# A top-2 expert stage given one DRAM region per expert, its routing and scattering spread over the scan stage ahead of it

## The chip, the cores and the metric

One core of a Trainium2 chip runs the whole program as one launch. The metric is device time in microseconds (us) of that core. The engines are PE (TensorE, matmuls and transposes), DVE (VectorE), ACT (ScalarE), POOL (GpSimd) and SP (SyncE, which here only issues DMAs); they run their own instruction lists and meet at semaphores.

## The reference

Two layers over x of 4 x 512 tokens of width 128. The second layer's scan and its expert stage are what the change touches.

```python
x = x + attention(layernorm(x))              # L0, 16 heads of 8
x = x + ffn_top1(layernorm(x))               # L0, 8 experts, inner width 352
x = x + state_space(layernorm(x))            # L1, 256 channels x 16 states
# L1, two of 8 experts for each token
def _L1_ffn_ref(x, w_router, w_gate, w_up, w_down):
    logits = jnp.einsum('th,eh->te', xf, w_router)
    topw, topi = jax.lax.top_k(jax.nn.softmax(logits, axis=-1), 2)
    topw = topw / jnp.sum(topw, axis=-1, keepdims=True)
    combine = jnp.einsum('tk,tke->te', topw, onehot(topi))
    gate = jax.nn.silu(jnp.einsum('th,eih->eti', xf, w_gate))
    up = jnp.einsum('th,eih->eti', xf, w_up)
    down = jnp.einsum('eti,ehi->eth', gate * up, w_down)
    return jnp.einsum('eth,te->th', down, combine)
# the scan: h = exp(delta*A) * h + delta*x*B ; y = C . h , over 512 steps for each batch
```

## The kernel before

`program` runs four functions one behind the other, each a block of its own: `attention` (tiles named a_), `routed_ffn` with tag f0 and one expert a token, `state_space` (m_), and `routed_ffn` with tag f1 and two experts a token. The profile drops the digit of f0 and f1: both are f_. Between two blocks all engines join. x stays in SBUF (`x_sb`, 16 token tiles of 128) from first to last.

`routed_ffn` has three parts. Routing: layer norm, transposes and logits for four groups of four token tiles, then for all tokens at once the best experts (L803 to L815), a count by matmuls over one-hot rows (L1032, L1035), and on DVE the place of each (token, expert) pair in an order sorted by expert. The inverse of that order is made by more matmuls over one-hot rows (L844 to L851, L1044), which gives `token` and `pair`: for each of NS tiles of 128 places, which token row to fetch and which pair row to write. NS is 23 for f0 and 39 for f1. Then the tile loop, a ring of four: POOL fetches the 128 token rows of a tile with an indirect DMA (`xs`, L986), PE transposes them (L1052), 12 matmuls with the expert's weights make gate and up (L1063), ACT and DVE make `hid`, 6 matmuls make y (L1072), ACT copies it (L958), and POOL scatters it to `pair_y` with a second indirect DMA (L1000). DVE reads the tile's expert number into a register and copies that expert's weights into `w_now` (L890). At the end SP reads `pair_y` back in order (L774), DVE and ACT weigh and add it to x, and SP stores x (L780).

`state_space` has 64 steps, 16 states for each of four batches. Step i: ACT makes `decay` (L1450, two buffers), POOL makes `inflow` (L1332, a ring of 4, from `b_all`, which SP loads, L1208), DVE scans (L1295, `state`, a ring of 3), PE multiplies the state by the output weights (L1519, 16 passes), and either DVE adds the result to x (L1284) or ACT scales it (L1420) and PE adds it up (L1539). The next batch's projections, convolution and norm stand at fixed steps of this loop, by tables: `PE_SIDE` for PE, `side` for ACT and DVE. They all pass through one PSUM bank (`m_misc`), which PE may fill again only when its last user has read it. The lines that set this are

```python
PE_SIDE = {0: [0], 1: [1], 2: [2], 3: [3], 4: [4], 5: [5], 6: [6], 7: [7], 9: [8], 11: [9], 12: [10]}
side = {2: [(tokens_turned,)], 3: [(gate_in, 0)], 4: [(gate_in, 1), (gates,)], 5: [(sizes, 0)],
        6: [(sizes, 1)], 8: [(softs,)], 10: [(convolved, 0)], 12: [(convolved, 1)], 13: [(b_out,)],
        14: [(c_out,)]}
```

## Time and profile before

| | |
|---|---|
| median of 3 runs | 761.63 us (760.0 to 763.03) |
| the profiled execution | 761.93 us, span 760.1 us |
| 0 to 248 us | attention |
| 248 to 354.5 us | f0, one expert a token, 23 tiles |
| 354.5 to 593.6 us | state space, 64 steps |
| 593.9 to 760.1 us | f1, two experts a token, 39 tiles |
| busy | PE 78%, DVE 66%, ACT 50%, POOL 47% |

The span is what the profiler saw between first and last instruction; 1.8 us of the execution lie around it. Since the four blocks follow one another, each is to be read by itself: what it waits for, not what the average says.

### The profile page before, as it was taken

The page shows a single profiled execution, that of the slowest core. Times are in us where ns is not written, and L with a number is a line of the kernel's source. Part 1 is how long each engine was busy: PE and PEld are TensorE (multiplying, and loading weights), DVE is VectorE, ACT ScalarE, POOL GpSimd, SP SyncE. Part 2 cuts the span into 40 slices and gives each one's busy share as a digit, 9 for nine tenths or more (in the row PEclk, how much of TensorE's full clock was granted, in tenths as well). Part 3 has the DMA queues.
Part 4 walks back from the last instruction along what each step waited for, and adds up shares of the span by engine and source line. Part 5 has one row for each costly group of instructions (what it writes and reads, how often), then busy time and mean ns, then how long its engine had stood idle before and what let it go on. Part 6 is the DMA issues. An engine that isn't in the chain of part 4 may idle for free. (4 is left out here: it accounts for less than half of the span.)

```text
span 760.1 us, 12878 instructions
## 1 busy us (share of the span) xinstructions
PE 590.9 (78%) x4469; PEld 448.2 (59%) x4469; DVE 503.6 (66%) x966; ACT 377.4 (50%) x770; POOL 354.9 (47%) x250
## 2 busy tenths in 40 slices
PE   2288999999997539882879989989978636888880
PEld 0145555556554538771367777777867536877770
DVE  7477778687650665444279889889899585544433
ACT  2124665756564214331769768777756303333332
POOL 6204032040000027773098788777784005777771
PEclk9998999999999559996989999999999657999996
DMA  2704013041000531122132231231330350111115
GB/s 89 198 9 165 3 61 110 3 138 33 3 2 1 184 139 39 45 48 67 57 107 61 81 101 42 89 95 42 113 101 12 99 206 29 49 48 45 46 45 177
DMA packets 43876, 56.63 MB, mean 74 GB/s; under 512 B 5104, under 2 KB 31024, under 8 KB 43824
## 3 DMA queue, kind: packets, MB, share of 16 engines
q1 hardware_dynamic: 38976, 46.57, 19.3%
q0 software_dynamic: 4608, 9.19, 4.5%
q8 instruction: 30, 0.49, 0.3%
q14 instruction: 22, 0.18, 0.1%
q10 hardware_dynamic: 240, 0.20, 0.1%
HBM read 35.81 MB, written 7.34 MB: 57 GB/s over the span
## 5 line engine op out<-in xcount | busy, mean ns | idle before, releaser
L1332 POOL TENSOR_TENSOR m_inflow<-m_dx,m_b_all 128x1024 f32<-128x1024 f32 x64 | 152.1, 2402 | 55.6 <-DVE m_state L1295 21.8
L1295 DVE TENSOR_TENSOR_SCAN m_state<-m_decay,m_inflow 128x1024 f32<-128x1024 f32 x64 | 145.3, 2284 | 18.2 <-POOL m_inflow L1332 7.7
L986 POOL DMA_INDIRECT f_xs<-f_tokens,f_token x62 | 66.5, 1072 | 178.5 <-DVE f_token L867 160.3
L1519 PEld LDWEIGHTS m_z<-pack_later_f,m_state 128*128 128x128 f32 x1024 | 125.4, 195 | 39.0 <-issue 25.1
L1519 PE MATMUL m_z<-pack_later_f,m_state 128*128 128x128 f32 x1024 | 128.2, 279 | 11.8 <-DVE x_sb L1284 6.5
L350 DVE TENSOR_REDUCE a_row_max<-a_mx 128x2 f32<-128x256 f32 (+3 forms) x128 | 102.4, 820 | 47.7 <-PE a_mx L635 47.3
L491 ACT ACTIVATE a_probs<-a_st 128x512 f32<-128x512 f32 x160 | 92.0, 596 | 70.6 <-PE a_st L607 68.4
L1450 ACT ACTIVATE m_decay<-m_rate,m_a_neg 128x511 f32<-128x511 f32 x128 | 83.5, 693 | 21.5 <-DVE m_state L1295 21.2
L1000 POOL DMA_INDIRECT f_pair_y<-f_y,f_pair x62 | 69.4, 1119 | 29.8 <-ACT f_y L958 17.3
L633 PE MATMUL a_mx<-a_KA,a_QA 96*128 96x128 bf16 (+3 forms) x256 | 67.5, 317 | 16.9 <-DMA a_QA<-a_parts 12.8
L897 DVE TENSOR_TENSOR f_hid<-f_sg,f_p_u 128x384 f32<-128x384 f32 x62 | 34.4, 554 | 69.5 <-PE f_p_u L1063 69.5
L605 PE MATMUL a_st<-a_QA,a_KA 99*128 99x512 bf16 (+3 forms) x256 | 67.4, 309 | 6.9 <-ACT a_probs L491 6.7
L890 DVE COPY f_w_now<-f_w_all 128x1152 f32 x62 | 47.9, 773 | 23.6 <-issue 17.1
L234 POOL TENSOR_TENSOR a_rest<-a_feat,a_parts 128x512 f32<-128x512 f32 x12 | 14.4, 1200 | 88.7 <-DVE a_parts L340 88.7
L1063 PE MATMUL f_p_g<-f_xsT,f_w_now 128*128 128x128 f32 x372 | 54.9, 286 | 0.0
L635 PE MATMUL a_mx<-pack_first_bf 128*128 128x128 bf16 x256 | 53.8, 229 | 0.0
L1063 PE MATMUL f_p_u<-f_xsT,f_w_now 128*128 128x128 f32 x372 | 53.4, 282 | 0.0
L1072 PE MATMUL f_p_y<-f_w_now,f_hid 128*128 128x128 f32 x372 | 52.6, 277 | 0.9 <-ACT f_y L958 0.9
L946 ACT COPY f_xsT<-f_p_turn 128x128 f32<-128x128 f32 x62 | 16.5, 266 | 72.3 <-PE f_p_turn L1052 72.3
L1063 PEld LDWEIGHTS f_p_g<-f_xsT,f_w_now 128*128 128x128 f32 x372 | 48.4, 198 | 0.6
L607 PE MATMUL a_st<-pack_first_bf 128*128 128x128 bf16 x256 | 48.7, 224 | 0.0
L1063 PEld LDWEIGHTS f_p_u<-f_xsT,f_w_now 128*128 128x128 f32 x372 | 48.5, 199 | 0.0
(208 smaller groups left out, 963.7 us busy)
## 6 DMA issues: line engine op xcount, KB each, us to landing
m_b_all<-m_b_kept SPq DMA_DIRECT2D x64, 256.0 KB, 3.3
f_w_all<-in_f_w SPq DMA_DIRECT2D x16, 576.0 KB, 7.9
a_QA<-a_parts SPq DMA_DIRECT2D x44, 128.0 KB
a_KA<-a_parts SPq DMA_DIRECT2D x44, 128.0 KB
f_back<-f_pair_y SPq DMA_DIRECT2D x12, 256.0 KB, 4.1
f_tokens<-f_xn SPq DMA_DIRECT2D x8, 256.0 KB, 2.3
x_sb<-in_x SPq DMA_DIRECT2D x4, 256.0 KB, 4.2
out<-x_sb SPq DMA_DIRECT2D x4, 256.0 KB, 2.4
```

The lines of the kernel that those rows point to most:

```text
L350: nc.vector.reduce_max(row_max[:, q % 2, r, 2 * p:2 * p + 2], mx[:, m % 2, :, 0:P * (r + 1)], AX_X).then_inc(mx_read, 1)
L491: nc.scalar.activation(dst, src, ACT.Exp).then_inc(exp_done, 1)
L605: mm(out, KA[0:ROWS + 3, b % 2, h, j * P:(j + 1) * P], QA[0:ROWS + 3, b % 2, h, j * P:S], start=True, stop=False)
L633: mm(mx[:, m % 2, a, 0:P * (r + 1)], QA[0:ROWS, b % 2, h, tiles[r]], KA[0:ROWS, b % 2, h, 0:P * (r + 1)], start=True, stop=False)
L635: last = mm(mx[:, m % 2, a, tiles[r]], ident_b[:], mask_q[:], start=False, stop=True)
L986: nc.gpsimd.indirect_dma_start(xs[:, s % RING, :], None, tokens, bass.IndirectOffsetOnAxis(ap=token[:, s:s + 1], axis=0)).then_inc(xs_in[s ...
L1000: nc.gpsimd.indirect_dma_start(pair_y, bass.IndirectOffsetOnAxis(ap=pair[:, s:s + 1], axis=0), y[:, s % RING, :], None).then_inc(y_out[s % ...
L1063: last = mm(to[:, k, c:c + P], w_now[:, r, w0 + c:w0 + c + P], xsT[:, k, :], start=True, stop=True)
L1295: nc.vector.tensor_tensor_scan(state[:, i % 3, :, :].rearrange("p h t -> p (h t)"), decay[:, i % 2, :, :].rearrange("p h t -> p (h t)"), i ...
L1332: nc.gpsimd.tensor_tensor(inflow[:, k, :, :], dx[:, b % 2, :, :], b_all[:, k, :] .rearrange("p (o t) -> p o t", o=1) .broadcast_to([P, HAL ...
L1450: last = nc.scalar.activation(decay[:, i % 2, half, 1:], rate[:, b % 2, half, 1:], ACT.Exp, scale=a_neg[:, half, n:n + 1])
L1519: last = mm(z[:, i % 2, t * P:(t + 1) * P], state[:, i % 3, half, t * P:(t + 1) * P], w_out[:, half, :], start=(half == 0), stop=(half == ...
```

## The change

f1 is taken apart. A new class `Regions` holds its routing state and makes its instructions, and `region_tiles` takes the place of the second `routed_ffn`. f0 stays `routed_ffn`.

- A DRAM tensor `sorted_x` has a region of 2048 rows for each expert, and behind them seven spare tiles. A row is 132 floats: a normalised token, its pair number, three zeros.
- In f0, POOL sets constants and two zeroed tiles (`R.constants`), and SP fills all of `sorted_x` with padding (`R.fill`), nine DMAs of 9.1 MB in all, behind f0's weight loads and ahead of f0's reads of `pair_y`.
- In the state space, SP loads f1's expert weights in batch 1. Batch r of tokens is routed during batch r + 1 of the scan: norm, transposes, logits, choice, count, place, by the table `ROUTES`; the place is its expert's region start plus a running count, so no order over all tokens is needed. POOL then scatters the batch's eight pair tiles into `sorted_x` with indirect DMAs (`SCATTERS`). The convolution, b and c of the next batch move one step back in `PE_SIDE` and `side`.
- The last batch is routed and scattered behind the last step, in the same block.
- In `region_tiles`, DVE works out from the counts each tile's expert and first row. SP reads that row into a register and loads the tile with one plain DMA. POOL copies the pair numbers out of the tile (128x1) and scatters y as before.

```diff
+class Regions:
+    def constants(self, pool):
+        nc.gpsimd.memset(self.pad[:], 0.0).then_inc(self.consts_ready, 1)
...
+        nc.gpsimd.memset(self.rows[:], 0.0).then_inc(self.consts_ready, 1)
...
+    def fill(self, sp):
+        sp.wait_ge(self.consts_ready, 2)
+        for e in range(E):
+            sp.dma_start(self.sorted_x[e * CAP:(e + 1) * CAP, :].rearrange("(k p) d -> p k d", p=P),
+                         self.pad[:, e:e + 1, :].broadcast_to([P, CAP // P, ROW])).then_inc(self.pad_out, 16)
...
+    def scatter(self, pool, b, v):
+        k, t = divmod(v, TT)
...
+        self.nc.gpsimd.indirect_dma_start(self.sorted_x, bass.IndirectOffsetOnAxis(ap=self.pos[:, b, v:v + 1], axis=0),
+                                          self.rows[:, b % 2, k, t, :], None).then_inc(self.rows_out[b % 2], 16)
...
+def region_tiles(nc, x_sb, R, out):
...
+            for s in range(NS):
+                row = sp.value_load(origin[0:1, s:s + 1], min_val=0, max_val=E * CAP + (NS - KT - 1) * P)
+                if s >= RING:
+                    sp.wait_ge(xs_psum, s - RING + 1)
+                    sp.wait_ge(pair_ready, s - RING + 1)
+                sp.dma_start(xs[:, s % RING, :], R.sorted_x[bass.ds(row, P), :]).then_inc(xs_in[s % RING], 16)
...
+            def numbers_of(s):
+                pool.wait_ge(xs_in[s % RING], 16 * (s // RING + 1))
+                nc.gpsimd.tensor_copy(pair[:, s:s + 1], xs[:, s % RING, D:D + 1].bitcast(U32)
+                                      ).then_inc(pair_ready, 1)
...
 def state_space(nc, x_sb, A, C, R):
-        PE_SIDE = {0: [0], 1: [1], 2: [2], 3: [3], 4: [4], 5: [5], 6: [6], 7: [7], 9: [8], 11: [9], 12: [10]}
+        PE_SIDE = {0: [0], 1: [1], 2: [2], 3: [3], 4: [4], 5: [5], 6: [6], 8: [7], 10: [8], 12: [9], 13: [10]}
+        ROUTES = {"stats": (2, 2), "std": (4, 5), "normalise": (5, 5), "turn": (7, 6), "turned": (9, 8), "again": (10, 9),
+                  "logits": (14, 7), "choose": (15, 8), "ranks": (15, 8), "place": (16, 10)}
+        SCATTERS = ([DS + 5 + v for v in range(R.KB)], [DS - 1] * R.KB)
...
+                if DS <= i and i % 2 == 0 and (i - DS) // 2 < E:
+                    R.weights(sp, A, (i - DS) // 2)
...
+            for v in range(R.KB):
+                R.scatter(pool, B - 1, v)
...
-        routed_ffn(nc, x_sb, A, C, "f0", 1)
-        state_space(nc, x_sb, C)
-        routed_ffn(nc, x_sb, A, C, "f1", 2, out)
+        R = Regions(nc, ctx, "f1", 2, C)
+        routed_ffn(nc, x_sb, A, C, "f0", 1, R)
+        state_space(nc, x_sb, A, C, R)
+        region_tiles(nc, x_sb, R, out)
```

In `ROUTES` a pair of numbers is the step, counted from the start of batch r + 1, at which the job stands for tokens of batches 0 and 1, and for those of batch 2. Its tiles are named f1r_.

The first place is the turn from one batch of the scan to the next on DVE. Before, from the step with m_rate on (L1295 is the scan):

```order
L1242 TENSOR_TENSOR m_rate<-m_rate,m_soft 128x1024
L1295 SCALAR_TENSOR_TENSOR m_state<-m_decay,m_inflow 128x1024
L1284 SCALAR_TENSOR_TENSOR x_sb<-m_z,m_c_cols,x_sb 128x128 x4
L1295 SCALAR_TENSOR_TENSOR m_state<-m_decay,m_inflow 128x1024 x6
```

After, from the same step of the scan's batch 1 (L1763 is the scan; left out are the rest of the first round of the choice and its second round):

```order
L1697 TENSOR_TENSOR m_rate<-m_rate,m_soft 128x1024
L1763 SCALAR_TENSOR_TENSOR m_state<-m_decay,m_inflow 128x1024
L1752 SCALAR_TENSOR_TENSOR x_sb<-m_z,m_c_cols,x_sb 128x128 x4
L1763 SCALAR_TENSOR_TENSOR m_state<-m_decay,m_inflow 128x1024 x4
L787 COPY f1r_logits<-m_misc 128x32
L792 TENSOR_REDUCE f1r_top<-f1r_logits 128x4
L793 TENSOR_TENSOR f1r_score<-f1r_logits,f1r_top 128x32
L794 TENSOR_TENSOR f1r_score<-f1r_score,pack_later_f 128x32
L796 TENSOR_REDUCE f1r_best<-f1r_score 128x4
L797 TENSOR_TENSOR f1r_onehot<-f1r_score,f1r_best 128x32
...
L1763 SCALAR_TENSOR_TENSOR m_state<-m_decay,m_inflow 128x1024
L821 TENSOR_TENSOR f1r_place<-m_misc,f1r_base 128x64
```

Before, six scans follow each other over the turn. Now fourteen small instructions stand between the last scan of a batch and the first of the next, and five, of which the row of L821 is the first, between that one and the second.

The second place is step 4 of a batch on ACT, where the gate's function table is loaded. Before:

```order
L1374 COPY m_gate<-m_misc 128x512
L1378 ACT_TABLE_LOAD
L1378 ACTIVATE m_gate<-m_gate 128x1024
L1450 ACT_TABLE_LOAD
L1450 ACTIVATE m_decay<-m_rate,m_a_neg 128x511 x2
```

After, in batches 1 and 2 of the scan:

```order
L1854 COPY m_gate<-m_misc 128x512
L1858 ACT_TABLE_LOAD
L1858 ACTIVATE m_gate<-m_gate 128x1024
L741 ACT_TABLE_LOAD
L741 ACTIVATE f1r_table<-f1r_eps 128x1
L743 ACTIVATE f1r_std<-f1r_mv,f1r_eps 128x4
L1940 ACT_TABLE_LOAD
L1940 ACTIVATE m_decay<-m_rate,m_a_neg 128x511 x2
```

One more table load and two small activations stand ahead of the next `decay`.

The third place is the tile loop of f1 on POOL. Before:

```order
L1000 DMA f_pair_y<-f_y,f_pair 9088x128
L986 DMA f_xs<-f_tokens,f_token 128x128
```

After, the same pair of rows on POOL, and the load's four rows on SP:

```order
L1472 COPY f_pair<-f_xs 128x1
L1482 DMA f1r_pair_y<-f_y,f_pair 6016x128
```

```order
L1330 TENSOR_LOAD f_origin
L1330 ISA x2
L1334 ISA
L1334 DMA f_xs<-f1r_sorted_x 128x132
```

One of two indirect DMAs per tile leaves POOL, and a register load with a plain DMA comes to SP.

## Rows read from the trace of the kernel before

**Rows 1.** Busy time by stretch: PE, PEld, DVE, ACT, POOL, clock, DMA share, GB/s.
```profile
260.00:270.00 10.00, 4.68 (x35) 4.53 (x33) 4.52 (x18) 0.59 (x1) 0.00 (x0) 0.50 1.01 402
...
631.00:744.00 113.00, 92.28 (x741) 86.14 (x741) 53.04 (x82) 41.20 (x118) 84.43 (x78) 0.97 0.16 45
744.00:760.00 16.00, 0.00 (x0) 0.00 (x0) 7.15 (x20) 5.11 (x16) 0.48 (x1) 0.58 0.68 201
...
sum 206.70, PE 190.65 PEld 152.09 DVE 187.39 ACT 149.21 POOL 162.82; mean PE 47.66 PEld 38.02 DVE 46.85 ACT 37.30 POOL 40.70
```

**Rows 2.** The chain that ended last, in f1: start, us, what.
```profile
635.09 1.28 PE f_p_g L1063 x6
...
639.71 0.28 ACT f_y L958
```

**Rows 3.** POOL's groups by shape: busy, mean ns, idle before by releaser.
```profile
L1000 POOL DMA_INDIRECT f_pair_y<-f_y,f_pair x62 | 69.4, 1119 | 29.8 <-ACT f_y L958 17.3 <-issue 12.5
L1323 POOL TENSOR_SCALAR m_taps<-pack_first_f,pack_later_f 128x128 f32<-128x128 f32 x8 | 4.7, 594 | 8.3 <-POOLq L672 8.3
L274 POOL MEMSET a_V<- 128x4096 f32 x1 | 3.5, 3511 | 0.3 <-POOLq L1632 0.3
L1632 POOL MEMSET const-float32-1.0<- 128x1 f32 x1 | 0.1, 98 | 0.0
```

**Rows 4.** Timeline of the tile loops: start, us, engine; f0's first tiles, f1's.
```profile
286.83 0.27 ACT L958 COPY f_y<-f_p_y 128x128 f32<-128x128 f32 x1 [0.40 <-PE f_p_y L1072]
...
291.07 0.27 ACT L958 COPY f_y<-f_p_y 128x128 f32<-128x128 f32 x1 [0.40 <-PE f_p_y L1072]
...
662.38 1.25 POOL L1000 DMA_INDIRECT f_pair_y<-f_y,f_pair  x1 [0.30 <-issue]
...
742.97 0.27 ACT L958 COPY f_y<-f_p_y 128x128 f32<-128x128 f32 x1 [1.09 <-PE f_p_y L1072]
```

**Rows 5.** Timeline of the routing in f0, and of the seam and first norm of f1.
```profile
254.25 1.12 PE L1012 MATMUL f_p_turn<-pack_first_f,f_xn 128*128 128x128 f32 x4 [1.16 <-DVE f_xn L793]
255.16 1.71 PE L1021 MATMUL f_p_rank<-pack_later_f,f_xnT 128*128 128x8 f32 x8
264.17 0.29 DVE L808 TENSOR_TENSOR f_score<-f_logits,f_top 128x128 f32<-128x128 f32 x1
269.59 0.17 DVE L838 CAST f_pos<-f_pos_f 128x16 int32<-128x16 f32 x1
278.86 1.51 DVE L890 COPY f_w_now<-f_w_all 128x1152 f32 x2 [1.06 <-issue]
...
592.88 0.69 DVE L1250 TENSOR_TENSOR x_sb<-m_acc,x_sb 128x512 f32<-128x512 f32 x1
593.95 0.17 DVE L787 MEMSET f_ones<- 128x128 bf16 x1 [0.38 <-PEq L1098]
...
596.65 1.11 DVE L793 TENSOR_SCALAR f_xn<-x_sb,f_mv,f_rstd 128x128 f32<-128x128 f32 x4
```

**Rows 6.** Timeline of the scan: DVE, POOL and ACT around step 5 and a batch's end.
```profile
395.90 1.28 ACT L1450 ACT_TABLE_LOAD   x1
398.58 2.29 DVE L1295 TENSOR_TENSOR_SCAN m_state<-m_decay,m_inflow 128x1024 f32<-128x1024 f32 x1 [2.74 <-issue]
...
472.44 1.21 DVE L1242 TENSOR_TENSOR m_rate<-m_rate,m_soft 128x1024 f32<-128x1024 f32 x1
472.68 5.68 POOL L1332 TENSOR_TENSOR m_inflow<-m_dx,m_b_all 128x1024 f32<-128x1024 f32 x2 [0.85 <-DVE m_state L1295]
485.69 20.92 POOL L1332 TENSOR_TENSOR m_inflow<-m_dx,m_b_all 128x1024 f32<-128x1024 f32 x9 [5.03 <-DMA m_b_all<-m_b_kept]
485.92 4.54 DVE L1295 TENSOR_TENSOR_SCAN m_state<-m_decay,m_inflow 128x1024 f32<-128x1024 f32 x2 [1.03 <-ACT m_decay L1450]
```

**Rows 7.** DMA issues: line, queue, count, KB each, us from issue to landing.
```profile
f_tokens<-f_xn SPq DMA_DIRECT2D x8, 256.0 KB, 2.3
```

**Rows 8.** SP's queue in f0: start, us, issues.
```profile
348.06 2.03 SPq L774 DMA_DIRECT2D f_back<-f_pair_y  x4
```

More of the change, by code:

```diff
@@ L775, in _ @@
                                  .rearrange("(n p) d -> p n d", p=P)).then_inc(back_in[b], 16)
-            if out is not None:
-                stored = sem("stored")
-                for b in range(B):
-                    sp.wait_ge(x_done, b + 1)
-                    sp.dma_start(out[b].rearrange("(n p) d -> p n d", p=P),
-                                 x_sb[:, b * TT:(b + 1) * TT, :]).then_inc(stored, 16)
-                sp.wait_ge(stored, 16 * B)
         @block.vector
@@ L1163, in state_space @@
                 uses += [(*PREPARE[k], b + 1) for k in PE_SIDE.get(n, ())]
+            uses += [(job, 0, r) for job, r in routing(i, PE_ROUTE)]
+        uses += [("turn", 0, B - 1), ("logits", 0, B - 1), ("ranks", 0, B - 1)]
         def by_act(i):
@@ L1193, in emptied @@
                     "x": (xi_ready, HALVES * b + half + 1), "b": (b_copied, b + 1), "c": (c_ready, b + 1),
-                    "delta": (size_ready, HALVES * b + half + 1), "conv": (xc_ready, HALVES * b + half + 1)}[job]
+                    "delta": (size_ready, HALVES * b + half + 1), "conv": (xc_ready, HALVES * b + half + 1),
+                    "turn": (R.xnT_ready, b + 1), "logits": (R.logits_read, b + 1), "ranks": (R.placed, b + 1)}[job]
         block = ctx.enter_context(nc.Block())
@@ L1273, in _, with route @@
             side = {6: [(gated, 0)], 7: [(gated, 1)], 10: [(rates,)]}
+            def route(job, b):
+                if job == "stats":
+                    dve.wait_ge(x_done, b + 1)
+                    R.stats_of(dve, b, x_sb, link)
+                elif job == "normalise":
+                    R.normalise(dve, b, x_sb, link)
+                elif job == "choose":
+                    full("logits", 0, b)
+                    R.choose(dve, b, bank("logits", 0, b), link)
+                else:
+                    full("ranks", 0, b)
+                    R.place(dve, b, bank("ranks", 0, b), link)
             def add(i):
@@ L1301, in _ @@
                         job(b + 1, *args)
+                for job, r in routing(i, ("place",)):
+                    route(job, r)
                 if i >= DVE_LAG and (i - DVE_LAG) % DS in BY_DVE:
@@ L1305, in _ @@
                     residual(b - 1)
+                for job, r in routing(i, ("stats", "normalise", "choose")):
+                    route(job, r)
             for i in range(N_STEPS - DVE_LAG, N_STEPS):
@@ L1309, in _ @@
             residual(B - 1)
+            for job in ("stats", "normalise", "choose", "place"):
+                route(job, B - 1)
         @block.gpsimd
@@ L1339, in _ @@
                     drive(b + 1)
+                for r in range(B - 1):
+                    for v, at in enumerate(SCATTERS[r == B - 2]):
+                        if i == DS * (r + 1) + at:
+                            R.scatter(pool, r, v)
+            for v in range(R.KB):
+                R.scatter(pool, B - 1, v)
         @block.scalar
@@ L1455, in _ @@
                         job(b + 1, *args)
+                for job, r in routing(i, ("std", "turned", "again")):
+                    route(job, r)
                 if i >= ACT_LAG and (i - ACT_LAG) % DS in BY_ACT:
@@ L1460, in _ @@
                     scale(i)
+            for job in ("std", "turned", "again"):
+                route(job, B - 1)
         @block.tensor
@@ L1508, in _, with route @@
                 convolve(half, 0, 0, DC)
+            def route(job, b):
+                out = ready_bank(job, 0, b)
+                {"turn": R.turn, "logits": R.logits_of, "ranks": R.ranks_of}[job](pe, b, out).then_inc(misc_full, 1)
             def outputs_of(i):
@@ L1558, in _ @@
                             convolve(half, b + 1, 2, DC)
+                for job, r in routing(i, PE_ROUTE):
+                    if job not in LATE:
+                        route(job, r)
                 outputs_of(i)
+                for job, r in routing(i, LATE):
+                    route(job, r)
             for i in range(N_STEPS - GATHER_LAG, N_STEPS):
@@ L1562, in _ @@
                     gather(i)
+            for job in PE_ROUTE:
+                route(job, B - 1)
 def program(nc, A, out):
```

373 lines of the change are left out of this document (369 added, 4 removed).

## The prediction, made before the changed kernel was run

> **What bounds the kernel now.** I read the stretches by busy time first, then the chain that ended last, then the waits inside the scan and inside the tile loops. The four blocks run one behind the other, so each is bound by itself. Two of them matter here.
>
> f1 has a front, a tile loop and an end. The front runs from the last add of the scan stage, which ends at 592.88 + 0.69 = 593.57 [rows 5], to the first gate matmul at 635.09 [rows 2]: 41.5 us of a chain of small steps. The tile loop runs from there to the last y, at 742.97 + 0.27 = 743.24 [rows 4]; the first y is ready at 639.99 [rows 2], so a tile takes (743.24 - 639.99) / 38 = 2.717 us. POOL is its bound: its 78 instructions there, two indirect DMAs a tile, are busy 84.4 of 113 us, 1.08 each [rows 1], and with 0.30 of issue ahead of each [rows 4] two make 2.76. How fast the other engines would go is seen in f0, before POOL has fallen behind: y of the first tile comes at 286.83 and of the third at 291.07, every 2.12 us [rows 4].
>
> The scan has no such single bound. In the 206.7 us from the first scan to the end of the last, DVE is busy 187.4, PE 190.7, POOL 162.8 and ACT 149.2 [rows 1]. DVE idles 19.3 us. Part of it is a wait of 2.74 us at step 5, behind ACT's table loads of 1.28 us, part about 1.03 at a batch's end, where POOL also waits 5.03 us for b [rows 6]. Work added to DVE, ACT or PE there is therefore not free.
>
> **The change part by part.** The sum is made against the profiled execution, 761.93 us, which is 0.3 above the median of 761.63; I take them as one.
>
> *1. The front.* From 593.57: the norm of one batch, 3.2, by f1's own first group, which takes from 593.95 to 596.65 + 1.11 = 597.76, 3.8, with two memsets and part of the second group's stats between; transposes 1.12 and logits 1.71 with a copy and the waits between them, 3.6; fourteen operations of the choice on 128x32, which lies between the 0.17 of 128x16 and the 0.29 of 128x128 [rows 5], say 0.22 with the gap, 3.1; counting matmuls 0.8; place 1.0. That is 11.7 us to the places. Eight scatters follow on POOL, which is undisturbed there; with 1.0 us (a little under the mean of 1.12 [rows 3]) and 0.30 of issue, that is 10.3 us. The seam costs 593.95 - 593.57 = 0.4. Eleven operations to the tile origins take 3.5 (three of them on 312 elements, 0.49 each by the 0.12 us per 128 elements that separates the two rows above). The scatters' landing is over by then. SP then needs a register load, for which the nearest row is DVE's 1.06 idle ahead of the first w_now [rows 5], and a landing of about 2.3 [rows 7]. DVE meanwhile has three more operations for the expert list (1.05), six for the pairs' weights with an exponential on ACT among them (1.6), its register load (1.06) and the first w_now (1.51 / 2) [rows 5], 4.5 us, and this ends last: 11.7 + 10.3 + 0.4 + 3.5 + 4.5 = 30.4. The gain is 41.5 - 30.4 = 11 us. Left out are the order over all tokens, its inverse, the token store and the weight load that filled DMA at 402 GB/s [rows 1]; the load moves under the scan.
>
> *2. The tile loop.* One indirect DMA leaves POOL. What comes is a 128x1 copy, between the 0.10 of a 128x1 memset and the 0.59 of a 128x128 tensor_scalar [rows 3], so POOL needs 1.12 + 0.3 + 0.1 to 0.6 + about 0.3, 1.8 to 2.3 a tile. SP needs a register load (about 1.1) and an issue (0.5: four take 2.03 [rows 8]), 1.6, and has four tiles of room. PE and its partners need 2.12. The gain is 38 x (2.717 - p): 22.7 at p = 2.12, 15.8 at 2.3. I take p = 2.25, nearer to f0's undisturbed row, as POOL comes close: 17.7 us.
>
> *3. The scan.* DVE gets, for each of three batches, stats and normalise 2.7 (the norm's 3.2 less the waits), choice 3.1, place 1.0: 6.8, together 20.4. ACT gets at step 4 a table load and two small activations, 1.8 us, where DVE already waits for it, twice; in the last batch, where no other table is due, two table loads and the same, of which about 1 is slack: 5.6 together. And b, c and the convolution stand a step later on PE. POOL's inflow of the next batch starts when b has landed, 485.69, and ends its first at about 488.0, where the scan that needs it follows at once (485.92 + 2.28 = 488.2) [rows 6]. One PE step later is about 2.6 us, of which 0.3 is room: 2.3 at the first turn, while at the other two the choice fills that hole. With nothing absorbed the scan grows by 20.4 + 5.6 + 2.3 = 28.3. The other end is full use of DVE's idle 19.3 us, +1. POOL's 16 scatters inside the loop, 21 us against some 44 idle, cost nothing as long as POOL leads by its ring of four; if not, a scatter is 1.3 us of scan each. SP's eight weight loads are 1.4 us each at 402 GB/s, ahead of b rows with a lead of some 7 us, nothing.
>
> A DVE operation and a POOL operation can also shut each other out. At 472.44 DVE adds m_rate, two SBUF inputs, until 473.65; POOL's two inflows start at 472.68 and take 5.68, which is 2 x 2.35 + 0.97, and 0.97 is exactly what DVE's had left [rows 6]. So POOL stood still until DVE was done. The reverse must then be expected for the two-input operations of choice and place and for normalise: one that comes after an inflow has begun waits up to 2.3 us. In seven places (normalise and place three times, choice in the last batch) that is up to 16 us; where POOL waits for b, at the choice of two batches, nothing. I take 4. Absorbed I take 12 of the 19.3. So +20, with bounds +1 and +44.
>
> The Trainium skill, SBUF — State Buffer, Who interferes with whom, says that the port pair which VectorE shares with GpSimd is an exclusive lock for a whole instruction, taken by VectorE copies in a two-port mode and by two-input operations against GpSimd's reads. With that rule the trace agrees, by the 0.97 us; at its full length in all seven places it would make the sum 768, and without any of it 752.
>
> *4. f0.* POOL's two big memsets (128x1980 and 128x2112), 0.86 ns an element by the row of 4096 [rows 3], 3.5 us together, run while DVE normalises; by the same exclusion they can hold the chain of f0's routing by up to 3.5. The fill of 9.1 MB goes out behind the weight loads, from about 271 on. At the rate of 512-byte rows, 201 GB/s at a share of 0.68, thus 296 at full [rows 1], it takes 31 us; at 256 KB in 2.3 us, 114 GB/s, a store's whole time [rows 7], 80 us, to 351. f0's reads of pair_y are issued at 348.06 [rows 8] on the same queue. Its gathers share the DMA engines meanwhile. I take 3 us in all, between 0 and 12.
>
> Sum: 761.9 - 11 - 17.7 + 20 + 3 = 756.2, said as 756.
>
> **The rivals.**
>
> *A, the scan absorbs most.* ACT has 57 idle us and DVE's holes lie just where the choice stands. Then the scan grows by 5 and the time is 741. Against it: PE and DVE are both above 90% and the jobs on PE share one bank, in order.
>
> *B, slower: the scan absorbs nothing and half of the shut-outs come.* Growth 28.3 + 8 = 36, time 761.9 - 28.7 + 36 + 3 = 772. It decides from a growth of 26, where the gains are used up. For it: the chain DVE to PE to ACT to DVE is closed in every step. Against it: 19.3 us of idle.
>
> *C, slower: the loop stays POOL's.* If w_now's copy (1.51 / 2 = 0.76 us a tile [rows 5]) shuts out POOL's copy and scatter for its whole length, a tile is POOL's 1.8 + 0.76 = 2.56; p = 2.6 gives a gain of 4.4 in place of 17.7, and 769. Against it: today the scatter at 662.38, beside such a copy, takes 1.25 where the mean of all is 1.12 [rows 3, 4], so little is lost. The Trainium skill, in the same section of the same page, has GpSimd's descriptor writes fully blocked during such a copy.
>
> *D, the fill is slow.* At 114 GB/s the reads of pair_y end some 6 us late and the gathers' landing grows past its room of about 2 us; f0 grows by 12, time 765.
>
> *E, the change doesn't do what it says:* the scatter of the last batch stays on the path anyway (counted in 1); if the last batch's 16 scatters ran after the scan, eight of them would add 10.3 us. They are issued behind the last inflow, some 20 us before the places are known, so I give this no chance of its own.
>
> **How the numbers follow.** The forecast has 0.42, with a range of its own of 748 to 764; A 0.20, B 0.14, C 0.14, D 0.10. A measurement here tells changes above 0.5%, 3.8 us: faster is below 757.8, slower above 765.4. The forecast's own range puts two thirds of its 0.42 below 757.8 and most of the rest within. Faster: 0.20 + 0.27 = 0.47. Slower: B, C, a few hundredths of the forecast and of D, 0.31. Same: 0.22. The range reaches from below A, 738, to B, 772.
>
> **What would show it.** The first gate matmul 30 us after the scan's last add; y every 2.25 us in f1's loop, with PE, not POOL, the releaser; POOL's 128x1 copies at 0.1 to 0.3 us; the first scan to the last 20 us longer, with longer waits at step 5 and holes ahead of place; f0's span 3 us longer and its reads of pair_y not late. I am wrong if the scan grows by less than 10 or more than 30, or if the loop stays above 2.4.

## The result, and the profile of the changed kernel

The changed kernel takes 792.92 us (median of 4 runs, 788.61 to 794.54) against 761.21 for the kernel before (4 runs, same chip): a ratio of 1.041, 95% interval 1.036 to 1.045. It is slower, and outside the range of 738 to 772. The profiled execution took 794.54 us with a span of 792.7, against 760.1: 32.6 us more. By stretches, each read from the same event in both traces:

| stretch | before | after | difference | forecast |
|---|---|---|---|---|
| start to f0's first VectorE instruction | 248.1 | 248.4 | +0.3 | 0 |
| f0, to the scan block's first statistics | 106.7 | 116.6 | +9.9 | +3 |
| head of the scan block | 26.0 | 26.2 | +0.2 | 0 |
| scans, first to end of last | 206.7 | 257.7 | +51.0 | +20 |
| last add of the scan block to first gate matmul | 41.5 | 33.1 | -8.4 | -11 |
| from there to the last y | 108.1 | 87.1 | -21.1 | -17.7 |
| last y to the end | 16.9 | 17.6 | +0.7 | 0 |

The last three rows sum to -28.8 for a forecast of -28.7, but that is two misses that cancel: the front gained 2.6 us less and the tile loop 3.4 more than forecast. The scans grew by 51.0 us, two and a half times the 20 they were given. The stretches of the scan loop in the changed kernel's trace (columns: stretch and its length, busy us of PE, PEld, DVE, ACT and POOL, granted clock, DMA share, GB/s), the whole loop first and then its four batches:

```profile
391.21:648.95 257.74, 215.50 (x1298) 169.76 (x1299) 229.61 (x318) 159.50 (x303) 185.31 (x96) 0.91 0.27 86
391.21:447.75 56.54, 51.64 (x308) 39.61 (x309) 46.36 (x51) 41.23 (x78) 43.64 (x22) 0.94 0.28 87
447.75:515.25 67.50, 57.47 (x357) 44.05 (x355) 60.03 (x85) 45.02 (x85) 50.53 (x24) 0.97 0.44 138
515.25:587.73 72.48, 59.22 (x349) 45.09 (x349) 63.01 (x92) 44.71 (x83) 49.12 (x25) 0.90 0.22 66
587.73:648.95 61.22, 47.17 (x287) 41.01 (x288) 60.21 (x93) 28.54 (x58) 42.01 (x26) 0.81 0.17 53
```

Against the loop's row in [rows 1], DVE's busy time rises by 42.2 us, from 187.4 to 229.6, though the forecast counted 20.4 us of work for it; its idle time does not fall but rises, from 19.3 to 28.1. The batches that carry routing are 12 to 19 us longer than before. Where the extra busy time lies is seen at the first batch's choice (DVE's timeline: start, us, instruction, and in brackets the idle time ahead of it with its releaser):

```profile
506.13 0.19 DVE L787 COPY f1r_logits<-m_misc 128x32 f32<-128x32 f32 x1 [2.02 <-PE m_misc L780]
506.48 0.19 DVE L792 TENSOR_REDUCE f1r_top<-f1r_logits 128x4 f32<-128x32 f32 x1 [0.16 <-DVE f1r_logits L787]
506.70 2.37 DVE L793 TENSOR_TENSOR f1r_score<-f1r_logits,f1r_top 128x32 f32<-128x32 f32 x1
509.10 2.28 DVE L794 TENSOR_TENSOR f1r_score<-f1r_score,pack_later_f 128x32 f32<-128x32 f32 x1
511.41 0.19 DVE L796 TENSOR_REDUCE f1r_best<-f1r_score 128x4 f32<-128x32 f32 x1
511.63 2.04 DVE L797 TENSOR_TENSOR f1r_onehot<-f1r_score,f1r_best 128x32 f32<-128x32 f32 x1
513.71 0.18 DVE L798 CAST f1r_onehot_b<-f1r_onehot 128x32 bf16<-128x32 f32 x1
514.24 0.19 DVE L793 TENSOR_TENSOR f1r_score<-f1r_logits,f1r_top 128x32 f32<-128x32 f32 x1
...
518.21 1.94 DVE L825 CAST f1r_pos<-f1r_pos_f 128x8 uint32<-128x8 f32 x1
```

and on POOL meanwhile:

```profile
504.35 9.28 POOL L1806 TENSOR_TENSOR m_inflow<-m_dx,m_b_all 128x1024 f32<-128x1024 f32 x4 [6.11 <-DMA m_b_all<-m_b_kept]
517.68 2.43 POOL L1806 TENSOR_TENSOR m_inflow<-m_dx,m_b_all 128x1024 f32<-128x1024 f32 x1 [4.06 <-DVE m_state L1763]
```

The same instruction, L793, takes 2.37 us at 506.70 and 0.19 at 514.24. POOL's four products end at about 506.7, 509.0, 511.3 and 513.6, and DVE's three long rows end at 509.1, 511.4 and 513.7, each with a product; the maxima between them (L792, L796), with one operand, take 0.19 at any time. A busy row of the profile thus holds waiting. All rows of this kind in the loop (choice 15.1 us, place 5.8, normalise 4.0, by what is over the shortest row of the same instruction) make 25 us.

In f0, the fill is issued from 264.17 on, and the clears stand on POOL ahead of it (timeline again, all engines):

```profile
248.29 1.75 POOL L706 MEMSET f1r_pad<- 128x1980 f32 x1 [81.49 <-POOLq L130]
248.59 1.49 DVE L963 TENSOR_SCALAR f_tile_rows<-pack_later_f 128x23 f32<-128x23 f32 x1
264.17 35.35 SPq L722 DMA_DIRECT2D f1r_sorted_x<-f1r_pad  x8
285.41 0.47 PE L1227 MATMUL f_p_turn<-pack_first_f,f_xs 128*128 128x128 f32 x1 [9.45 <-DMA f_xs<-f_tokens,f_token]
303.60 0.47 PE L1227 MATMUL f_p_turn<-pack_first_f,f_xs 128*128 128x128 f32 x1 [4.24 <-DMA f_xs<-f_tokens,f_token]
```

The f_tile_rows instruction took 0.18 before. PE waits 9.45 us for the first tile's gather, where it waited 4.80 before:

```profile
279.15 0.48 PE L1052 MATMUL f_p_turn<-pack_first_f,f_xs 128*128 128x128 f32 x1 [4.80 <-DMA f_xs<-f_tokens,f_token]
```

In all of f0 its waits for gathers are 21.4 us, for 14.0 before, which is most of the 9.9.

Last the front and the tile loop, which answer to [rows 2, 4]:

```profile
676.12 0.95 POOL L837 DMA_INDIRECT f1r_sorted_x<-f1r_rows,f1r_pos  x1 [0.30 <-issue]
680.02 0.17 DVE L1354 TENSOR_TENSOR f_count<-f1r_base,f1r_first 128x8 f32<-128x8 f32 x1 [13.45 <-PEq L1537]
693.49 0.83 PE L1504 MATMUL f_p_g<-f_xsT,f_w_now 128*128 128x128 f32 x6
695.61 0.83 PE L1504 MATMUL f_p_g<-f_xsT,f_w_now 128*128 128x128 f32 x6
695.72 0.19 POOL L1472 COPY f_pair<-f_xs 128x1 uint32<-128x1 uint32 x1
696.86 0.98 POOL L1482 DMA_INDIRECT f1r_pair_y<-f_y,f_pair  x1 [0.94 <-ACT f_y L1445]
697.73 0.83 PE L1504 MATMUL f_p_g<-f_xsT,f_w_now 128*128 128x128 f32 x6
```

A tile here takes 2.12 us, 2.14 in the mean of all; POOL waits 0.94 for ACT ahead of the scatter (38.0 us in all), so it is no bound any more, and PE is: it is busy 84.4 of the 85 us from 690 to 775.

### The profile page after: what moved, and what is told of

Its sections match the earlier page's. It is cut to its first block and busy times, and to the rows that moved or that the text cites. A ratio compares the mean times of both kernels' runs of the same rounds, so it can differ in the third digit from the quotient of the medians.

```text
span 792.7 us, 13287 instructions
## 1 busy us (share of the span) xinstructions
PE 594.4 (75%) x4439; PEld 453.3 (57%) x4439; DVE 528.5 (67%) x1011; ACT 384.2 (48%) x780; POOL 353.4 (45%) x289
## 5 line engine op out<-in xcount | busy, mean ns | idle before, releaser
L1763 DVE TENSOR_TENSOR_SCAN m_state<-m_decay,m_inflow 128x1024 f32<-128x1024 f32 x64 | 145.6, 2281 | 23.1 <-ACT m_decay L1940 10.3
L2018 PE MATMUL m_z<-pack_later_f,m_state 128*128 128x128 f32 x1024 | 139.3, 294 | 18.2 <-DVE x_sb L1752 10.9
L1482 POOL DMA_INDIRECT f1r_pair_y<-f_y,f_pair x39 | 39.7, 1017 | 40.3 <-ACT f_y L1445 38.0
L635 PEld LDWEIGHTS a_mx<-a_KA,a_QA 96*128 96x128 bf16 x256 | 25.6, 100 | 39.4 <-DMA a_QA<-a_parts 15.8
L1752 DVE SCALAR_TENSOR_TENSOR x_sb<-m_z,m_c_cols,x_sb 128x128 f32<-128x128 f32 x144 | 39.8, 339 | 4.9 <-PE m_z L2018 4.9
L607 PEld LDWEIGHTS a_st<-a_QA,a_KA 99*128 99x128 bf16 x256 | 25.2, 98 | 30.9 <-issue 13.8
L837 POOL DMA_INDIRECT f1r_sorted_x<-f1r_rows,f1r_pos x32 | 31.5, 983 | 22.6 <-DVE f1r_pos L825 15.6
L1161 POOL DMA_INDIRECT f_xs<-f_tokens,f_token x23 | 24.2, 1050 | 35.0 <-DVE f_token L1042 25.0
L1388 DVE COPY f_w_now<-f1r_w_all 128x1152 f32 x39 | 29.7, 761 | 15.0 <-PE f_p_y L1513 14.0
L580 PE MATMUL a_pv<-a_probs,a_V 128*32 128x256 f32 (+3 forms) x512 | 37.8, 436 | 0.7 <-ACT a_probs L493 0.7
L1395 DVE TENSOR_TENSOR f_hid<-f_sg,f_p_u 128x384 f32<-128x384 f32 x39 | 21.6, 555 | 21.7 <-PE f_p_u L1504 21.7
```

Of the source, the lines that this page charges most:

```text
L607: mm(out, KA[0:ROWS + 3, b % 2, h, j * P:(j + 1) * P], QA[0:ROWS + 3, b % 2, h, j * P:S], start=True, stop=False)
L635: mm(mx[:, m % 2, a, 0:P * (r + 1)], QA[0:ROWS, b % 2, h, tiles[r]], KA[0:ROWS, b % 2, h, 0:P * (r + 1)], start=True, stop=False)
L1752: nc.vector.scalar_tensor_tensor(out=xt, in0=z[:, i % 2, t * P:(t + 1) * P], scalar=c_cols[:, b % 2, t, n:n + 1], in1=xt, op0=ALU.mult, op ...
L1763: nc.vector.tensor_tensor_scan(state[:, i % 3, :, :].rearrange("p h t -> p (h t)"), decay[:, i % 2, :, :].rearrange("p h t -> p (h t)"), i ...
L2018: last = mm(z[:, i % 2, t * P:(t + 1) * P], state[:, i % 3, half, t * P:(t + 1) * P], w_out[:, half, :], start=(half == 0), stop=(half == ...
```

## The experiments

Theory L: DVE's routing instructions with two SBUF operands, and its casts and normalise rows, wait for POOL's products of 2.35 us, about 25 us of the 51. Rivals: DVE's plain work and a closed chain (O), the shifted turns on PE (S), POOL's scatters (G), ACT's tables (T). For f0: the fill (F). Times are medians; the ratio is to the kernel before, run beside each on the same chip. "Loop" is from the first scan to the last scan's start; it is 204.5 us before and 255.5 in the changed kernel.

**1. POOL held back beside the routing.** In POOL's loop, ahead of the product:

```
+ HOLDS = [(R.numbered, 25, 2), (R.hot_ready, 33, 2), (R.placed, 34, 1),
+          (R.numbered, 41, 4), (R.hot_ready, 49, 4), (R.placed, 50, 2),
+          (R.numbered, 57, 6), (R.hot_ready, 60, 6), (R.placed, 62, 3)]
+ for job, at, count in HOLDS:
+     if i == at: pool.wait_ge(job, count)
```

> The changed kernel, with GpSimd holding back the inflow product that would run beside a group of routing instructions on VectorE (normalise, choice, place), by waits on semaphores that reach a constant. Nothing is left out. Theory L (the growth of the scan loop from 206.7 to 257.75 us is VectorE's own routing work of about 20 us and about 25 us of waiting for the port that it shares with GpSimd, seen as durations of 2.0 to 2.9 us of instructions that take 0.2 or 1.1 alone): the choice's is_equal and mult rows and the normalise rows fall back to 0.19 and 1.1 us, the loop shortens by 18 to 22 us, to about 237, and the time falls from 792.9 to about 773. Rival O (the own work of VectorE and a chain of waits that routing closes through the one shared PSUM bank, with the long durations lying in slack): the rows shorten, but the loop by less than 5 us. Rival W (holding GpSimd back makes it the late engine): VectorE waits for inflow by more than it gains and the time stays at 790 to 800.

Measured: 766.86 us, ratio 1.0066 (1.0041 to 1.0091), where the changed kernel has 1.041: 26 us back by nine waits added to another engine. The loop is 231.7, 23.8 shorter. The choice of the same batch in this kernel's trace:

```profile
501.58 0.19 DVE L793 TENSOR_TENSOR f1r_score<-f1r_logits,f1r_top 128x32 f32<-128x32 f32 x1
501.81 0.19 DVE L794 TENSOR_TENSOR f1r_score<-f1r_score,pack_later_f 128x32 f32<-128x32 f32 x1
502.25 0.19 DVE L797 TENSOR_TENSOR f1r_onehot<-f1r_score,f1r_best 128x32 f32<-128x32 f32 x1
506.99 0.17 DVE L825 CAST f1r_pos<-f1r_pos_f 128x8 uint32<-128x8 f32 x1
```

DVE's busy time in the loop falls from 229.6 to 212.1: of the 23.8 us, 17.5 are busy time and the rest idle time. The long rows of choice and place are all but gone, but DVE's addition m_rate of the third batch now lasts 5.21 us for 1.20. L holds; O (the long rows lie in slack) and W (POOL becomes the late engine) do not explain the main part.

**2 and 3. Probes in the kernel before.** Six chained instructions on DVE after the scans of turns 3 and 15 of each batch, with two operands or with one:

```
+ if n in (3, 15):
+     for j in range(6):
+         probe(nc.vector.tensor_tensor(probe_c[:], probe_a[:], probe_b[:], ALU.add))   # 2
+         probe(nc.vector.reduce_max(probe_c[:, :, 0], probe_a[:], AX_X))                # 3, in its place
```

> The kernel before, with two groups of six chained small additions on VectorE in each batch (128 x 32, both operands in SBUF, results used by nobody), after the scans of turns 3 and 15: eight groups, 48 instructions. Theory L: at turn 3 GpSimd has one inflow product to make at that moment, so one of the six (at most two) lasts 1 to 2.4 us and the others 0.1 to 0.2; at turn 15, where GpSimd comes from waiting for the rows of the next batch and has several products ahead of it, three or more last that long. In sum 16 to 40 us more on VectorE, of which the time shows 10 to 35 (761 to 771 to 796). Rival O: 48 short rows of 0.1 to 0.2 us with their semaphore steps, 6 to 10 us in all, of which the time shows 0 to 8.

> As the probe of two operands, but each of the 48 instructions is a maximum over one SBUF operand of 128 x 32 (result 128 x 4). Theory L: none of them waits for GpSimd, each lasts 0.1 to 0.2 us, VectorE's busy time grows by 6 to 10 us and the time by 0 to 8. Rival O: the same as for two operands, within 2 us. A theory that any VectorE instruction waits for GpSimd's products: the same long rows as with two operands.

Measured: 786.50 us (1.0305, 1.0272 to 1.0338) with two operands, the loop +24.3; 764.60 (1.0034, 1.0013 to 1.0055) with one, the loop +2.1. Two-operand groups, second batch's edge and turn 3:

```profile
433.85 7.12 DVE L1305 TENSOR_TENSOR m_probe_c<-pack_first_f 128x32 f32<-128x32 f32 x6
452.62 3.35 DVE L1305 TENSOR_TENSOR m_probe_c<-pack_first_f 128x32 f32<-128x32 f32 x6
```

POOL beside the first of them, and then DVE with one operand:

```profile
430.93 9.31 POOL L1339 TENSOR_TENSOR m_inflow<-m_dx,m_b_all 128x1024 f32<-128x1024 f32 x4 [3.93 <-DMA m_b_all<-m_b_kept]
```

```profile
434.99 1.28 DVE L1305 TENSOR_REDUCE m_probe_c<-pack_first_f 128x4 f32<-128x32 f32 x6
```

At turn 3 of the last three batches POOL has one product to make and one probe waits (3.35 for 1.28); where POOL has four in a row, as it does after waiting for b, three wait (7.12, 7.64, 7.41), and so they do at turn 3 of the first batch (6.84), where POOL has products in a row as well. The last batch's edge, with no product left, took 1.29. The eight groups cost 40.3 us of DVE with two operands and 10.2 with one. This is L by itself, in a kernel without this routing, for additions with two operands; casts and normalise rows had no probe of their own.

**4. The shifted turns alone, in the kernel before.**

```
- PE_SIDE = {..., 6: [6], 7: [7], 9: [8], 11: [9], 12: [10]}
+ PE_SIDE = {..., 6: [6], 8: [7], 10: [8], 12: [9], 13: [10]}     # and ScalarE's copies at 11, 13, 14, 15
```

> The kernel before, with nothing but the shifted turns of the second convolutions and of b and c on TensorE (8, 10, 12, 13 for 7, 9, 11, 12) and of their copies on ScalarE (11, 13, 14, 15 for 10, 12, 13, 14). Theory S (the rows of the next batch reach GpSimd one turn later, which nothing covers): 2.3 to 4.2 us for each of three batches, 7 to 12.6 us in all, the time 768 to 774. Rival: GpSimd's lead of up to four products covers it and the time stays within 2 us of 761.

Measured: 764.92 us (1.0033, 1.0015 to 1.0050), the loop +3.9. It is about half of the least that S forecast (7), but real: DVE's waits for m_inflow grow from 5.3 to 11.2 us, and its other waits shrink by 1.6.

**5. The fill in the attention block.** The constants on POOL after the second batch's parts, the fill on SP behind the block's last transfer:

```
@@ attention, SyncE @@
   sp.wait_ge(later_in, 32)
+  R.fill(sp)
@@ routed_ffn @@
-  R.fill(sp)            # SyncE
-  R.constants(pool)     # GpSimd
```

> The changed kernel, with the tiles of constants that the regions need made by GpSimd in the attention block and the fill of the regions in DRAM issued by SyncE at that block's end, not within the first routed stage; nothing is left out. Theory F (the fill's 8.45 MB took the engines and the order of the queue from the first routed stage's gathers, and the clears on GpSimd held VectorE): the first routed stage falls from 116.6 to about 107 us and the time from 792.9 to 783 to 785. Rival: the stage is longer for another reason (its own code or its memory laid elsewhere), and the time stays at 791 to 794. Rival: the attention block's own small transfers are held by the fill, and the 9 us move there.

Measured: 793.84 us (1.0425, 1.0396 to 1.0454). f0 fell by 10.2 us, to 107.2 from its first instruction to the scan block's first aggregate (117.4 in the changed kernel, 107.5 before), and the attention block grew by 9.4. What came is the last rival: the attention block's own transfers are held and the cost moves there. PE's waits there, in the stretch of the fill:

```profile
PE a_st L611 <- DMA a_QA<-a_neg_max: 5.4, 2, 3.2
```

(us in total, times, the longest). That transfer, 12 KB, goes out on ACT's queue, the fill on SP's, so it is not the order within a queue: the DMA engines were at a share of 1.17 and 268 GB/s in that stretch (170 to 205 us). These waits are 5.4 of the 9.4 us; the rest was not traced to its rows.

**6. Old turns, later transposes.** `PE_SIDE` and ACT's `side` are as before the change. In `ROUTES`, for the first two batches, "turn" (the transposes) stands at turn 13, and "turned" and "again" (ACT's copies) and "logits" at 15.

> The changed kernel, with the turns of the second convolutions, b and c as they were before the change (7, 9, 11, 12 on TensorE; 10, 12, 13, 14 on ScalarE), and for the first two batches the transposes of the routing moved to turn 13, their copy and the second copy of the rows to 15, the logits to 15; nothing is left out. The shift alone cost the kernel before 3.6 us. Theory S (that cost stands inside the 51 us too): 3 to 5 us less, 788 to 790. Rival: the later transposes put a new wait on the logits (TensorE waits for ScalarE's copy at turn 15, VectorE for the logits), and the time is 792 to 797. By theory L the products that come one turn sooner leave GpSimd less to make up while VectorE chooses, so of the long rows of the choice some become short: up to 5 us more gained, 783 to 786.

Measured: 781.77 us (1.0260, 1.0226 to 1.0293), 11 less, the loop 246.2. The new wait came, 5.15 us ahead of the logits' copy where it had been 2.02. It helped all the same: POOL all but finished its four products in that time (they end at 504.0, the choice begins at 502.74), and of the choice one row of 0.73 for 0.19 was left of three long ones, while place kept one of 2.42. The gain is larger than L's own branch had it.

**7 and 8. Together.** 7 is 1 with 5, 8 is 7 with 6.

> GpSimd held back beside the routing's instructions as in the first experiment (766.9 us), and the fill moved to the attention block's end. If the two costs are apart and add: 766.9 less 8 to 10, so 757 to 759, a little under the kernel before (761.4). If the fill's cost was hidden in part behind the other: 760 to 765.

> As the last one, with the turns of the convolutions, b and c unshifted too. If all three costs add: 757 to 759 less 3 to 4, so 753 to 756, about 1% under the kernel before. If the logits at turn 15 bring a wait of their own of 2 us or more for each of two batches: 757 to 762.

Measured: 768.16 us (1.0080, 1.0053 to 1.0107) and 771.25 (1.0140, 1.0104 to 1.0176). Both miss: 5's fill moves its cost, and with POOL held back 6 has nothing to repair, so its wait of 5.15 us is plain loss (loop 237.0 for 231.7).

**9 and 10. The fill in the scan loop.** 17 pieces of half a region, one behind each b row of turns 1 to 17, with 1's nine waits (9) or without the three at the norm (10). The constants are made at the end of POOL's work in f0, and the expert weight loads start four turns later:

```
  sp.dma_start(b_all[:, i % AHEAD, :], ...).then_inc(b_in[i % AHEAD], 16)
+ if i:
+     R.fill(sp, i - 1)
```

> GpSimd held back beside the routing's instructions as in the first experiment (766.9 us), and the fill cut into 17 pieces, one behind each b row of turns 1 to 17 of the scan loop; the constants are made at the end of the first routed stage's work on GpSimd. Nothing is left out. The attention block lost 9.4 us when the whole fill ran beside it, as the first routed stage did. Theory C (the fill costs where transfers are waited for at once, and a b row is fetched up to four products ahead): the first routed stage falls to about 107 us, the scan loop grows by less than 2, and the time is 757 to 760. Rival D (the fill costs about 9 us wherever it stands, 8.45 MB at 270 to 280 GB/s being 31 us of all engines): the loop's first batch grows by 7 to 10 us, GpSimd waiting for m_b_all, and the time is 764 to 768.

> As the last one, without the three waits that hold GpSimd back beside the normalisation (six waits are left, beside choice and place). In the first experiment VectorE's sum of rates in the third batch lasted 5.21 us for 1.20 alone, beside GpSimd making up products it had been held from. By theory L each normalise group gets its 1.1 to 1.8 us of waiting back, 3 to 4 us in all, and that 4 us row shortens by as much: within 2 us of the last one. If holding GpSimd back there only moved the wait, 2 to 4 us less than the last one.

Measured: 763.45 us (1.0012, 0.9993 to 1.0031) and 769.30 (1.0099, 1.0074 to 1.0124). In 9, f0 is back at 108.3 us, with f0's tiles where they were, so its 9.9 us are the fill and the clears and not where the memory lies; the loop is 2.7 longer than in 1; C was right in kind and the time stands between the two forecasts. m_b_all took a median of 7.4 us to land in the first batch, where 3.3 is the median in the kernel before, and is fetched up to four products ahead. In 10 the normalise groups took 2.22, 5.01 and 5.53 us, dearer than forecast, and the row of m_rate stayed long (5.88). In 9 that row read

```profile
419.18 4.65 DVE L1702 TENSOR_TENSOR m_rate<-m_rate,m_soft 128x1024 f32<-128x1024 f32 x1
```

with POOL at four products from 413.44 to 422.74: one instruction of 1.20 us that waited through the gap between two products and got in only when POOL had run out of them.

**11. Two more waits**, (rate_ready, 13, 2) and (rate_ready, 44, 4). **12. The one-operand probes on top of it.**

> As the one with nine waits and the fill in the loop (763.5 us), with two waits more: GpSimd makes no product 13 of the first batch and no product 12 of the third before VectorE has added the rates, an addition over 128 x 1024 that lasted 4.65 and 5.23 us there beside GpSimd's products, and 1.20 alone. By theory L both rows fall to 1.2 to 2.5, the loop from 234.4 to 227 to 230, and the time to 757 to 760, at or a little under the kernel before (762.4). Rival W (GpSimd is now short of lead): VectorE waits for m_inflow by as much more, and the time stays at 762 to 765.

> As the last one, with 48 chained maxima over one operand (six after the scans of turns 3 and 15 of each batch), which added 9.0 us to VectorE's busy time in the kernel before, but only 2.2 to its scan loop and 3.3 to its time: the rest went into idle time. Theory A (the routing has used up that idle time, which is why its own work of 20 us was absorbed by nothing): 7 to 9 us more than the last one. Rival: VectorE's idle time in the loop still takes small work in, and the difference is 2 to 4 us.

Measured: 761.40 us (0.9994, 0.9970 to 1.0019) and 762.00 (1.0004, 0.9985 to 1.0024). In 11 both long rows are gone, but DVE's waits for m_inflow rise from 4.3 to 7.6 us and for m_decay from 4.7 to 9.9: the loop is 233.5, hardly shorter, nearer to W. DVE's busy time fell by 6.9 us and the loop by 0.9, so a long row that goes is not always time that comes back. Theory A falls: 48 more instructions cost 0.6 us of loop.

**13 and 14. The probes at turns 7 and 12** in 11's kernel and in the kernel before; **15. 11 without the square root**, so its rows have another scale.

> As the one with eleven waits and the fill in the loop (761.4 us, loop 233.5), with the 48 one-operand maxima after the scans of turns 7 and 12 instead of 3 and 15, where VectorE sat in front of a stall that it would have waited out anyway. Theory P (small work on VectorE costs its own length where no stall follows it, and nothing where one does): the loop grows by 7 to 9 us, to 240 to 243, and the time by as much. Rival (another engine sets the loop's length): 0 to 3 us.

> The kernel before with the same 48 maxima after turns 7 and 12. Theory P: 7 to 9 us more in the scan loop (211 to 213 for 204.4) where after turns 3 and 15 they cost 2.2. Rival: 2 to 3 us again, wherever they stand.

> As the one with eleven waits and the fill in the loop, with the square root of the routing's deviations left out, and with it its table: ScalarE copies the variance in its place, so the normalised rows have another scale. Two table loads of 1.28 us and an instruction go from each of three batches in the loop, 5 to 6 us of ScalarE. Theory T (they stand in the chain from decay to scan): the loop shortens by 4 to 6 us. Theory P (they lie in front of VectorE's work at turns 2 to 5, which fills that stall): less than 2 us.

Measured: 764.54 us (1.0021, 0.9997 to 1.0045), loop +3.3; 765.64 (1.0023, 0.9997 to 1.0050), loop +3.4; 761.67 (0.9981, 0.9959 to 1.0003), loop -0.1. P falls: a place behind turn 7 or 12 costs a third of its length, not all. T falls: ACT's two more table loads a batch cost nothing that shows.

**16. 11 without the scatters in the loop**, so the rows of the first three batches never reach the regions. **17. One group of 14 probes at turn 15** in the kernel before.

> As the one with eleven waits and the fill in the loop (761.4 us, loop 233.5), with the 24 scatters of rows inside the scan loop left out: the rows of the first three batches never reach the regions, and the results are scattered by tile number. In a turn with a scatter GpSimd needs 2.38 + 0.17 + 1.00 = 3.55 us, against 3.2 to 3.3 of a turn of VectorE. Theory G (GpSimd has become a second bound of the loop): the loop shortens by 6 to 15 us. Rival: its lead covers the scatters, 0 to 3 us.

> The kernel before, with one group of 14 chained one-operand maxima (3.1 us) after the scan of turn 15 of each batch, 12.4 us in all, 9.3 of them with a batch behind. Theory Q (idle time in front of a place takes in about 1 us of a group, and what is over costs its length): the loop grows by 5 to 8 us where the six-instruction groups cost 2.2. Rival: less than 3 us, the same as for small groups, so that the routing's choice does not stand in the loop by its length.

Measured: 756.19 us (0.9908, 0.9882 to 0.9933), loop -3.2; 765.68 (1.0036, 1.0016 to 1.0057), loop +2.8. By the profile the scatters cost 3.2 us of loop, at the rival's upper end; DVE's busy time falls with them, from 209.5 to 205.8, as the long normalise rows (1.44 and 1.94 in 11) are gone. Q falls.

**18. The last batch's scatters in the next block**, on top of 11:

```
@@ state_space, GpSimd @@
-            for v in range(R.KB):
-                R.scatter(pool, B - 1, v)
@@ region_tiles, GpSimd @@
+            for v in range(R.KB):
+                R.scatter(pool, B - 1, v)
             for s in range(RING - 1):
                 numbers_of(s)
```

> As the one with eleven waits and the fill in the loop (761.4 us), with the eight scatters of the last batch issued by GpSimd in the block of the second routed stage, not at the end of the state space's, so that VectorE's origin and weight instructions (3.5 us and the first w_now copies) run beside them. There the last scatter ended at 643.9, VectorE began at 646.9 and the first gate product ran at 654.7. If the step between blocks (2.9 us) is now paid ahead of the scatters and the rest lies beside them: scatters end at about 646.5, first gate product at 651 to 652, time 757 to 758.5, 0.5% under the kernel before. Rival (VectorE's small instructions with two operands in SBUF meet the scatters, or the loads wait for the last rows to land): no gain, 761 to 762.

Measured: 756.20 us, ratio 0.9928 (0.9901 to 0.9955). This version is under both kernels, 0.7% under the kernel before and, by the two ratios, 0.9928 / 1.0406, 4.6% under the changed one. The tile origins now lie beside the scatters:

```profile
632.12 0.17 DVE L1357 TENSOR_TENSOR f_count<-f1r_base,f1r_first 128x8 f32<-128x8 f32 x1 [0.83 <-PEq L1542]
632.84 0.95 POOL L842 DMA_INDIRECT f1r_sorted_x<-f1r_rows,f1r_pos  x1 [15.99 <-issue]
```

The front is 28.8 us where 11 has 32.3, as forecast; the step between blocks took 0.8 us, not 2.9, with POOL free.

## Why the prediction was wrong

*Front.* -8.4 for -11. Places came after 11.5 us (said 11.7), the scatters took 9.8 (10.3), the tile origins 3.5 (3.5), with 0.8 from the places to the first scatter. The last 4.6 (4.5) ended with SP's load of the second tile, landed at 687.57, where the prediction had DVE's copy of w_now end last. The term that was off is the seam, priced at 0.4 and measured at 2.95 between the end of the last scatter and DVE's first instruction. In experiment 18, where POOL is free and the scatters come behind the seam, it took 0.83; why it is dearer behind the scatters no run settled.

*Tile loop.* -21.1 for -17.7. The mechanism was right and p mis-sized, 2.14 in the mean and not 2.25: PE bounds it. Rival C did not come, but not because the copies leave POOL alone. Of the 39 scatters, 31 meet no copy of w_now and take 0.96 to 0.99 us, and one meets the last 0.05 of one; the seven that start inside a copy take 1.18 to 1.27:

```profile
709.53 0.76 DVE L1388 COPY f_w_now<-f1r_w_all 128x1152 f32 x1 [0.85 <-PE f_p_y L1513]
709.87 1.27 POOL L1482 DMA_INDIRECT f1r_pair_y<-f_y,f_pair  x1 [0.94 <-ACT f_y L1445]
```

That costs nothing here, since POOL has 0.94 us to spare. The Trainium skill, SBUF — State Buffer, Who interferes with whom, has descriptor writes blocked by such copies; these rows agree in kind: the scatters lose 0.2 to 0.3 us where 0.33 to 0.42 of the copy was left.

*Scan: the step that failed.* The prediction had read the exclusion in the right direction ("the reverse must then be expected") and then sized it wrongly in three sentences. "In seven places ... up to 16 us" counted one wait for a group. A group pays for each of its locked instructions as long as POOL has products in hand: three in the first choice, by the rows of 506 to 514, and about three of six in the probes of experiment 2. "Where POOL waits for b, at the choice of two batches, nothing" was the wrong way round: POOL came out of its wait at 504.35 with four products to make, and DVE began to choose at 506.13. "I take 4" is the mis-sized term; it measured 25 us in the rows. Experiments 1 and 2 show it; 1 takes 24 us of loop back.

*Scan: "Absorbed I take 12 of the 19.3."* DVE's idle time rose instead, by 8.8 us. The probes show that the kernel before does take small work in: 7.1 to 8.5 us of one-operand work grew its loop by 2.1 to 3.4 (experiments 3, 14, 17). What the routing adds makes new idle time as well: 3.9 of loop by the shifted turns (4), 4.0 us of waiting for logits in two batches, and 3.2 by the scatters (16; the prediction had "cost nothing"), though in part by way of DVE's rows. The terms "ACT tables 5.6" and "PE step 2.3" came out at about 0 (15) and 3.9 (4).

*What stays open.* With the long rows gone (11) the loop is still 29 us over the kernel before. The shift, the logits' wait and the scatters are 11 of it, DVE's own work 17 (its busy time of 209.5 less 187.4 and about 5 of long rows left: normalise 2.8, choice 1.9, place 0.4); these make 28, so hardly any of the routing's own work would be absorbed. Why these groups are not absorbed where probes of one operand are, at whatever turn, no run settled: size and place of the groups and ACT's tables were tried and fell.

*f0.* +9.9 for +3, within its bounds of 0 to 12. The range and not the value saw it. Of the 35 us that the issue of the fill takes, the first gathers lie inside, and the clear's 1.3 us came as the exclusion has it. The reads of pair_y were not late, landing in 3.9 us.

*The rivals.* B was nearest in kind: it decides from a growth of 26, and gave 772 with half of the shut-outs; it had 0.14. Its 28.3 with 25 of waiting for its 8, and f0 at 10, come close to what was measured, in part by luck, since its tables (5.6) came out at about 0 and its scatters at nothing.

## What to carry to other kernels

- A small instruction on VectorE with two SBUF operands can cost the length of GpSimd's instruction beside it, and again for the next one in a chain as long as GpSimd has products in a row: 0.2 us turned into 2.3, three times in a group. Read the longest of a group against its shortest in the timeline: busy time hides this wait.
- If GpSimd has lead, make it wait on constants while the group runs; nine waits gave back 26 us here. Holding it back too much makes it the late engine: two waits more gave back 0.9 us of loop. Work placed where GpSimd has just been waiting for data is placed worst.
- A bulk fill of DRAM costs where small transfers are waited for: 9 to 10 us in f0 and in the attention block, 2.7 in pieces in the scan loop, where everything is fetched several steps ahead.

## What the runs showed of the chip that was not expected

- The waiting is not fair. Each next small instruction of a chain finds GpSimd's next product begun (2.37, 2.28, 2.04 us in a row), and one addition of 1.20 us lasted 4.65 and 5.23 (experiment 9) and 5.88 (10). The Trainium skill, SBUF — State Buffer, Who interferes with whom, lets the first to issue keep the pair for its whole instruction. The rows of that choice agree: each starts behind the start of a product and ends with it. The long additions do not: the one of 419.18 had begun before the product of 420.40, and still ended only at 423.83, 1.1 us after that product.
- Conversions seem to take part: a cast of 128x8 to uint32 took 1.94 us for 0.17, a tensor_scalar of 128x23 took 1.49 for 0.18 beside a clear on GpSimd. Of 48 maxima over one operand beside the same products none was over 0.19.
- TensorE's granted clock went down with the waits: 0.91 over the changed loop, 0.98 before, 0.96 in experiment 11; its busy time there was 215.5, 190.7 and 204.4 us. The clock does not set the loop's length: experiment 6 had 0.90 and a loop 9.3 us shorter than the changed kernel's.
